# Moving waits, score banks and one step boundary of a gated cross-attention block with a ternary feed-forward

## What was changed

The list of the two banks changes: the last chunk of the values (V2) and y leave it and go to score banks 1 and 2, and Kn, a half of the keys of batch b+3, moves from the end of a step to unit 7. Two scores of the next batch but one are made at the end of a step, with their maxima, in steps whose next step is 2 to 6. DVE takes gelu's magnitude (`largest`) among the Newton steps of the next step, reads the second half of the hidden layer after `minus_max`, and normalises batch b+3 instead of b+2. ACT copies q2T after raw, takes the squares in the next step after its first exponentials, and calls gelu on two columns ahead of raw (`load_gelu`). In step 1 the magnitudes of w2 come ahead of the first exponentials, and w2 is loaded earlier. The core of the diff:

```diff
@@ -282,15 +287,15 @@
         P0_AT, STEPS_AT, P1_AT = 4, 6, 8
-        V0_AT, V1_AT, Q1T_AT, H0_AT, H1_AT, Q2T_AT = 5, 6, 8, 9, 10, 11
+        V0_AT, V1_AT, KN_AT, Q1T_AT, H0_AT, H1_AT, Q2T_AT = 5, 6, 7, 8, 9, 10, 11
         LATER = 2
-        HEADS_BY = [0, 0, 1, 2, 3, 5, 6, 7, 9, 11, 13, 16, 16]
+        HEADS_BY = [0, 0, 2, 3, 4, 5, 6, 7, 9, 11, 13, 16, 16]
...
-        EARLY, QUIET = 5, 3
+        EARLY, QUIET = 6, 1
@@ -303,16 +308,17 @@
                 self.grouped = 0 < n < NB - 1
+                self.ahead_of = 2 if 1 < n < NB - 1 else 0
                 self.up = 0 <= n - 1 < NB
...
                 self.names = [name for name, there in [
-                    ("Vb", n == 0), ("m1", n == 0), ("m0", n == -1), ("V01", n == 0), ("K0", n <= 0), ("xT", n == 0), ("xT", n == -2),
+                    ("ws1", n == 1), ("Vb", n == 0), ("m1", n == 0), ("m0", n == -1), ("V01", n == 0), ("K0", n <= 0), ("xT", n == 0), ("xT", n == -2),
                     ("Q", n == -2), ("m2", n == 0), ("K1", kqv), ("xT", kqv and n not in (-2, 0)),
                     ("Q", kqv and n != -2),
-                    ("V01", maxs and n > 0), ("m3", n == 0), ("ws1", n == 1),
-                    ("q1T", up), ("h0", up), ("h1", up), ("q2T", down), ("Kn", self.ahead), ("ws0", n == 0), ("V2", maxs and attn),
-                    ("rawT", attn), ("y", down and n < NB - 1), ("cnT", attn), ("dense", attn)] if there]
+                    ("V01", maxs and n > 0), ("m3", n == 0), ("Kn", self.ahead),
+                    ("q1T", up), ("h0", up), ("h1", up), ("q2T", down), ("ws0", n == 0),
+                    ("rawT", attn), ("cnT", attn), ("dense", attn)] if there]
                 self.v_heads = 0 if n == 0 else HEADS_BY[V1_AT + 1]
@@ -437,9 +443,13 @@
                 if b >= 0 and b + 3 < NB:
-                    before, name = (st, "Vb") if b == 0 else (STEPS[b + 1], "V2")
-                    sp.wait_ge(full[before.bank(name)], before.before(name) + 1)
+                    if b == 0:
+                        sp.wait_ge(full[st.bank("Vb")], st.before("Vb") + 1)
+                    else:
+                        sp.wait_ge(v2_full, b)
                     load_ctx(b + 3)
+                if b == 0:
+                    sp.dma_start(w2_sb[:, :, :], w2T).then_inc(s_w2, 16)
                 if st.kqv:
@@ -452,7 +462,6 @@
                     sp.dma_start(row_sb[:, R1:R1 + F], rows[R1:R1 + F].partition_broadcast(P)).then_inc(s_b1, 16)
-                    sp.dma_start(w2_sb[:, :, :], w2T).then_inc(s_w2, 16)
                 if st.down:
@@ -764,6 +774,11 @@
+            def load_gelu(b):
+                wait(act, gelu_loaded, b)
+                nc.scalar.activation(first_gelu[:, :], ones[:, 0:2], ACT.Gelu).then_inc(gelu_loaded, 1)
@@ -802,6 +817,9 @@
                     return
+                if b == 1:
+                    magnitudes(1, 0)
+                    magnitudes(1, 1)
                 for u in range(UNITS):
@@ -814,6 +832,10 @@
                         exps(b, u)
+                    if st.down and b < NB - 1 and u == 0:
+                        squares(b - 2)
+                    if b > 0 and st.ahead and u == KN_AT:
+                        k_evict(b + 3, st, "Kn")
                     if b == 0 and u == 0:
@@ -828,33 +850,36 @@
                         magnitudes(0, u - 10)
-                    if b == 1 and u in (4, 5):
-                        magnitudes(1, u - 4)
                     if st.kqv and u == (6 if b == 0 else K_AT):
...
                         q_evict(b + 2, st)
-                    if st.kqv and u == (8 if b == 0 else P0_AT):
+                    if st.kqv and u == (9 if b == 0 else P0_AT):
                         part0(b + 2, st)
-                    if st.kqv and u == (10 if b == 0 else P1_AT):
+                    if st.kqv and u == (11 if b == 0 else P1_AT):
                         part1(b + 2)
...
                         q1T_evict(st)
-                    if st.down and st.attn and u == Q2T_AT:
+                    if st.down and st.attn and not st.grouped and u == Q2T_AT:
                         q2T_evict(st)
-                if st.ahead:
+                if b == 0:
                     k_evict(b + 3, st, "Kn")
+                if st.up and b < NB - 1:
+                    load_gelu(b - 1)
                 if st.attn:
...
                                          ACT.Copy).then_inc(raw_done, 1)
+                if st.down and st.grouped:
+                    q2T_evict(st)
                 if st.up:
                     gelu(b - 1, st)
+                if b >= NB - 2:
                     squares(b - 1)
@@ -1048,19 +1085,17 @@
-                link(V.tensor_scalar(vin[:, 0:1], mvf[:, 1:2], 1.0 + EPS, EPS * EPS, ALU.mult, ALU.add), between)
+                n[0] += 1
+                V.tensor_scalar(vin[:, 0:1], mvf[:, 1:2], 1.0 + EPS, EPS * EPS, ALU.mult, ALU.add).then_inc(dve, 1)
+                between()
+                if with_down:
+                    down_stats(b - 1)
+                dv.wait_ge(dve, n[0])
...
-            def down_stats(b, with_up):
-                dv.wait_ge(sq_done, b + 1)
-                ins = V.tensor_scalar(vin[:, 1:2], ss[:, :], 1.0 / F, EPS, ALU.mult, ALU.add)
-                if not with_up:
-                    link(ins)
@@ -1089,11 +1124,19 @@
-            def result(b, st, name="y", scale=dq[:, 1:2]):
+            def step_result(b):
+                dv.wait_ge(y_full, b + 1)
+                bank = 1 if b == NB - 3 else 2
+                wait(dv, out_done[b % 2], 16 * (b // 2))
+                dv.wait_ge(xb2_ready, b + 1)
+                V.scalar_tensor_tensor(out=yo[:, b % 2], in0=ps_s[0:LQ, bank, 0:D], scalar=dq[:, 1:2], in1=xb2[:, b % 2],
+                                       op0=ALU.mult, op1=ALU.add).then_inc(y_ready, 1)
+            def result(b, st, name, scale):
                 ps = given(dv, st, name)
-                if b >= 2:
-                    dv.wait_ge(out_done[b % 2], 16 * (b // 2))
+                dv.wait_ge(out_done[b % 2], 16 * (b // 2))
+                dv.wait_ge(xb2_ready, b + 1)
                 V.scalar_tensor_tensor(out=yo[:, b % 2], in0=ps[0:LQ, 0:D], scalar=scale, in1=xb2[:, b % 2],
@@ -1180,41 +1223,46 @@
                     place[0] += 1
-                    if st.up and at_ == 0:
-                        if st.kqv:
-                            norm(b + 2)
+                    if at_ == 0:
+                        if b == 1:
+                            weight_scale(1, st)
+                        maxes(b + 1, st.ahead_of, min(early, 1))
                     elif st.up and at_ == 1:
                         centre(b - 1)
+                        maxes(b + 1, max(st.ahead_of, 1), min(early, 2))
                     elif st.up and at_ == 2:
...
-                if st.down:
-                    down_stats(b - 2, st.up)
+                    elif st.down and at_ == QUIET + EARLY:
+                        largest(b - 2)
                 if st.up:
-                    up_stats(b - 1, between)
-                if st.up or st.down:
+                    up_stats(b - 1, between, st.down)
+                if st.up:
                     scales(st.up, st.down, between)
                 done = early
-                for job, after in (("V01", st.v_heads), ("ws", HALF if b == 2 else 0), ("h0", st.heads_by(H0_AT + 1)),
-                                   ("h1", st.heads_by(H1_AT + 1)), ("", NH)):
+                for job, after in (("V01", st.v_heads), ("w0", 0), ("w1", NH - 6 if b == 2 else 0), ("h0", st.heads_by(H0_AT + 1)),
+                                   ("", NH)):
                     after = max(after, done)
...
                         values(b + 1, st, job)
-                        if b == 1:
-                            weight_scale(1, st)
-                    elif job == "ws" and b == 2:
+                    elif job == "w0" and b == 2:
                         bounded(1, 0, F)
-                    elif job in ("h0", "h1") and st.up:
-                        hidden(st, int(job[1]))
-                        if job == "h1" and b == 2:
-                            bounded(1, F, 2 * F).then_inc(w_bounded, 1)
+                    elif job == "w1" and b == 2:
+                        bounded(1, F, 2 * F).then_inc(w_bounded, 1)
+                    elif job == "h0" and st.up:
+                        hidden(st, 0)
                 if st.maxs:
                     minus_max(b + 1)
+                if st.up:
+                    hidden(st, 1)
+                if st.maxs:
+                    if st.ahead:
+                        norm(b + 3)
                     if b == 0:
@@ -1225,8 +1273,10 @@
                 if st.down and b < NB - 1:
-                    result(b - 2, st)
-                if st.up:
+                    step_result(b - 2)
+                if b + 1 < NB:
+                    maxes(b + 2, 0, STEPS[b + 3].ahead_of)
+                if st.up and b == NB - 1:
                     largest(b - 1)
@@ -1380,7 +1423,14 @@
```

(83 more changed lines are left out.)

1 line of the change is left out of this document (removed).

## The program it belongs to

```python
def bitlinear(x, w, b):
    xq = act_quant(rmsnorm(x))      # round(x * 127 / max|x|) by rows
    wq = weight_quant(w)            # round(w / mean|w|) clipped to -1..1
    return einsum("bsd,fd->bsf", xq, wq) + b

x = x + tanh(g_xattn) * dense(softmax(q(layernorm(x)) @ k(ctx).T / 4) @ v(ctx))   # 16 heads, D = 256
h = gelu(bitlinear(layernorm(x), w1, b1))                                         # F = 1024
x = x + tanh(g_ffn) * bitlinear(h, w2, b2)
```

## Where the time went without the edit

| | before |
|---|---|
| three timed runs, us | 220.95, 219.65, 215.55 |
| median, us | 219.65 |
| profiled execution, its own time, us | 216.41 |
| its span in the profile, us | 213.9 |
| mean granted TensorE clock | 0.95 |
| busy: PE, DVE, ACT, POOL | 85%, 75%, 63%, 34% |

### Profiler output for the unedited kernel

One profiled execution on the slowest core, in us unless ns is written; L12 is line 12 of the kernel. 1 busy time (PEld: TensorE's weight loads), 2 busy tenths in 40 slices (PEclk: granted clock), 3 DMA queues, 4 the chain that ended last, 5 costly groups with the idle time before them and its releaser, 6 DMA issues.

```text
span 213.9 us, 5010 instructions
## 1 busy us (share of the span) xinstructions
PE 181.0 (85%) x1847; PEld 119.0 (56%) x1855; DVE 160.8 (75%) x492; ACT 134.4 (63%) x240; POOL 73.2 (34%) x88
## 2 busy tenths in 40 slices
PE   8698998997979797789988998899878997775683
PEld 8466645465756474466646665675645564442242
DVE  3663697748967899969966996699788878449882
ACT  2225647823865967597759875987791578881430
POOL 7051444663096009511740174017411301400210
PEclk9999999679999999999999999999996999999658
DMA  5655888747355205502451145005500000000001
GB/s 160 234 149 139 233 198 293 222 133 242 126 145 140 71 3 144 144 21 72 130 146 40 59 133 153 20 3 142 142 20 3 2 4 21 3 0 0 19 0 38
DMA packets 19267, 21.11 MB, mean 99 GB/s; under 512 B 2388, under 2 KB 17172, under 8 KB 18988
## 3 DMA queue, kind: packets, MB, share of 16 engines
q1 hardware_dynamic: 18786, 20.60, 33.8%
q10 hardware_dynamic: 458, 0.20, 0.4%
HBM read 7.84 MB, written 0.82 MB: 40 GB/s over the span
## 4 chain that ended last, share of the span: by engine, by line
PE 42%; DVE 29%; issue 13%; ACT 6%; DMA 5%; SPq 2%; POOL 1%; DVEq 0%; ACTq 0%; POOLq 0%
DVE mx L957 12%; PE ps_o L1491 6%; PE ps_m L1363 5%; PE ps_m L1387 5%; PE ps_s L1411 5%; PE ps_t L1469 4%; PE ps_m L1375 3%; DMA w_sb<-wT 3%; DVE hb L1089 2%; DMA row_sb<-rows 2%; DVE va L999 2%; PE ps_m L1554 2%; PE ps_s L1672 1%; DVE x L1035 1%; PE ps_s L1425 1%
## 5 line engine op out<-in xcount | busy, mean ns | idle before, releaser
L721 ACT ACTIVATE pr<-ps_t 128x400 f32<-128x400 f32 (+1 forms) x96 | 44.2, 502 | 30.4 <-PE ps_t L1469 29.5
L957 DVE TENSOR_REDUCE mx<-ps_s 100x1 f32<-100x361 f32 x112 | 54.1, 525 | 5.7 <-PE ps_s L1411 5.2
L1411 PE MATMUL ps_s<-stk_k,stk_q 96*128 96x361 bf16 x112 | 31.1, 334 | 5.0 <-DVE mx L957 3.9
L1491 PE MATMUL ps_o<-pr,va 128*32 128x100 f32 (+1 forms) x768 | 29.6, 262 | 0.9 <-ACT pr L721 0.9
L1469 PE MATMUL ps_t<-stk_q,stk_k 98*128 98x100 bf16 x384 | 27.5, 210 | 1.4 <-ACT stk_q L747 0.8
L1469 PEld LDWEIGHTS ps_t<-stk_q,stk_k 98*128 98x128 bf16 x384 | 21.9, 99 | 8.4 <-issue 2.0
L1363 PE MATMUL ps_m<-ctx_sb,w_sb 128*128 128x361 f32 x64 | 23.8, 499 | 2.0 <-DVE hb L1089 1.7
L1387 PE MATMUL ps_m<-w_sb,ctx_sb 128*128 128x256 f32 (+1 forms) x88 | 24.3, 400 | 0.0
L582 POOL TENSOR_TENSOR xb<-x,b2g 100x256 f32<-100x256 f32 x8 | 5.9, 738 | 49.5 <-DVE mvf L1047 49.5
L1491 PEld LDWEIGHTS ps_o<-pr,va 128*32 128x32 f32 (+1 forms) x768 | 16.2, 111 | 10.8 <-issue 5.8
L1411 PEld LDWEIGHTS ps_s<-stk_k,stk_q 96*128 96x128 bf16 x112 | 10.1, 100 | 19.4 <-DVE mx L957 15.2
(11 more groups left out here) (201 smaller groups left out, 331.6 us busy)
## 6 DMA issues: line engine op xcount, KB each, us to landing
stk_k<-parts SPq DMA_DIRECT2D x42, 180.5 KB, 2.9
stk_q<-parts SPq DMA_DIRECT2D x46, 64.0 KB, 2.4
ctx_sb<-ctxT SPq DMA_DIRECT2D x8, 361.0 KB, 3.8
stk_k<-parts SPq DMA_DIRECT2D x12, 90.2 KB, 2.3
w_sb<-wT SPq DMA_DIRECT2D x4, 256.0 KB, 5.4
w_sb<-w1T SPq DMA_DIRECT2D x1, 1024.0 KB, 7.2
w_sb<-w2T SPq DMA_DIRECT2D x1, 1024.0 KB, 6.7
out<-yo SPq DMA_DIRECT2D x8, 100.0 KB
```

What stands on the lines that cost most here:

```text
L721: nc.scalar.activation(pr[0:KEYS[c], u % EXPS, :], ps_t[0:KEYS[c], u % 2, 0:G * LQ], ACT.Exp, scale=SCALE).then_inc(exp_done, 1)
L957: V.reduce_max(mx[:, s:s + 1], ps_s[0:LQ, s % 3, 0:LK], AX_X).then_inc(s_read, 1)
L1411: MM(ps_s[:, s % 3, 0:LK], stk_q[0:TR, b % RING, s, :], stk_k[0:TR, b % RING, s, :], start=True, stop=True).then_inc(s_full, 1)
L1491: last = MM(ps_o[32 * j:32 * j + 32, g * LQ:(g + 1) * LQ], va[0:KEYS[c], b % 2, c, s, :], pr[0:KEYS[c], u % EXPS, j * LQ:(j + 1) * LQ], st ...
```

## Measured

The kernel now needs 1.2% more time.

The changed kernel took 218.28 us (median of 20 runs, 215.34 to 221.53), the kernel before 218.25 us in its 20 runs. Runs of one kernel differ by several per cent with the granted TensorE clock (of the changed kernel's, those at a mean of 0.911 took 220.9 to 221.5 us, those at 0.957 and 0.958 215.3 to 215.9), so each ratio is taken over the faster runs of both kernels alone, those within 1.5% of a kernel's fastest. That ratio is 1.012 with a 95% interval of 1.007 to 1.017. So nothing was won: the medians are equal, and by the ratio about one per cent was lost.

The account below looks back on a forecast made before the run. TensorE was taken to set the pace in steady steps, so only its idle time could be won. Gains of 4.5 us (steps 1 to 5), 0.5 (step 6) and 1 (w2's magnitudes), 6 us, gave 212.0 us, range 207.0 to 217.5.

Parts of the forecast that it names:

- three idle times of TensorE in a steady step: TensorE's waits of 0.58 us (Kn's bank), 0.49 (dense product's bank) and 0.21 (normalised xn), together 1.28 us a step, would be touched.
- TensorE's busy time: In steady steps, 19.34 of 21.20 and 19.25 of 21.10 us; reordering could only win idle time, at most some 1.9 us.
- 0.9 us would stay won in each of steps 1 to 5: Of 1.28 us of TensorE waits a step, about 0.9 us was expected to stay won, 4.5 us over these steps.
- Step 6, for which 0.5 us was forecast: Step 6 has only the part where y leaves the dense product's bank; 0.5 us was expected to be won.
- Step 1's magnitudes of w2: Pieces of 1.15 and 1.04 us on step 1's chain of waits; done before the first exponentials, they should return 1 us.
- The way named for a loss: Down product waits for both ACT copies, third score for y's reading; about 1 us in seven boundaries, near 224 us; slower: 0.10.
- The base of 217.5 us: Assumed time of the kernel before, some 217.5 us, from which the 6 us forecast gain was taken.

## Afterwards

### Why the prediction was wrong

The main cause of the measured outcome, equal medians and about one per cent lost by the ratio, is that GpSimd's operations came to lie on two tiny DVE operations near the end of a step, the negations of the row maxima, for which TensorE waits. In the changed kernel these take 8.4 us in all against 2.4 us when GpSimd is kept away. With GpSimd kept away from them in all steps the kernel took 211.9 us, 0.978 of the kernel before (0.968 to 0.989); with it kept away in step 1 alone 212.0 us, beside 217.8 us for the changed kernel on the same chip. That these times are the predicted 212.0 us is luck, since the terms behind it came out otherwise. In the two profiles, both 213.9 us long, a step (from one writing of x1 to the next) moved by:

| step | forecast, us | before, us | after, us | moved, us |
|---|---|---|---|---|
| 1 | -1.9 | 21.39 | 24.24 | +2.85 |
| 2 | -0.9 | 23.38 | 23.43 | +0.05 |
| 3 | -0.9 | 21.15 | 20.09 | -1.06 |
| 4 | -0.9 | 21.15 | 20.14 | -1.01 |
| 5 | -0.9 | 19.67 | 20.09 | +0.42 |
| 6 | -0.5 | 20.99 | 19.69 | -1.30 |
| all else | 0 | 86.17 | 86.22 | +0.05 |

Step 1 alone makes 4.75 of the 6.0 us that were missed.

- The prediction added up three idle times of TensorE in a steady step, for the bank of Kn (0.58 us), for the bank of the dense product (0.49) and for the normalised x before its transpose (0.21), and let 0.9 us of them stay won. For steps 3 and 4 that was right in size, and the three waits did go. But a wait of 0.81 and 0.86 us for the negations came, and TensorE's busy time, which the prediction took as fixed, fell from 19.30 to 18.96 us, so the agreement is partly luck. With the negations free the gain is 1.5 us a step (19.62 us).
- That 0.9 us would stay won in each of steps 1 to 5: this step failed, and it carried 4.5 of the 6 us. It counted the old waits for all five steps alike, and it did not ask what the moved GpSimd addition would meet. In the trace before, step 1 has none of the three waits (dense waits 0.20 us there, for another operation), and step 5 has only 0.53 us of them. In the kernel before the addition stood at the start of a step, on the centring of x1, which it stretched from 0.34 to 0.86 us and which was not on the chain that ended last in steps 2 to 5; at the end of the step, next to a second one, it stretches both negations from 0.17 to about 0.7 us, and TensorE waits 0.86 us for them. In step 1 the maxima are ready earlier, as intended, and so arrive when a 1.9 us subtraction has just begun: the negations take 1.89 and 0.65 us, TensorE waits 2.27 us, and in two executions of the changed kernel the granted clock went to half right behind, for 6.8 and 3.4 us. Step 1 grew from 21.39 to 24.24 and 23.21 us.
- In step 2 the old waits went too, but the clamp of w2's first half, which nine of the sixteen maxima follow on DVE, took 2.61 us beside GpSimd's operations (1.66 us in the kernel before, 0.68 us alone), and TensorE waited 2.70 us for the maxima behind it. That this took the gain of step 2 is read from the trace and not shown by an experiment: the wait is 2.7 us in every variant that was run, also with the negations free.
- Step 5 was put with steps 1 to 4, although no Kn is made in it. It went from 19.67 to 20.09 us. That the changed kernel's steps 4 and 5 are equally long, with and without Kn's 1.4 us of matmuls, shows that TensorE's work alone no longer sets their pace. In step 4 the chain that ended last lies on DVE for 9.0 of 20.1 us: the Newton steps, gelu's magnitude of 1.2 us among them, the maxima and the negations. With the negations free in all steps but step 1, steps 3 to 5 are equal again, 0.5 us shorter.
- Step 6, for which 0.5 us was forecast, won 1.3 us at a granted clock of 0.92 before and 0.91 after. The runs do not show why it won more.
- Step 1's magnitudes of w2, which were to give 1 us back: they left the chain, and TensorE's wait of 1.25 us for them went. With the negations freed as well step 1 takes 21.4 to 21.9 us in executions of which 3 to 4 us ran at half clock, so a gain is likely there. A rough estimate of its size: two executions of the changed kernel differ by 1.03 us in step 1 for about 3 us more of half clock; at that rate step 1 without half clock would take about 22 us with the holds and about 20.5 without them, against 21.39 before. With the part on w2 undone the kernel took 213.6 us, because the later maxima miss the subtraction.
- The way named for a loss, the down product held by two copies on ACT, did not come about: TensorE shows no wait at that product in step 4 of the changed kernel. The loss came by another way.
- The base of 217.5 us was 0.8 us under the median of 20 runs, 218.25; that is small beside the rest.

What stays open is the half clock. The profiled executions hold about 15 to 36 us of it (the mean granted clock lies between 0.965 and 0.917; twice what it lacks of 1, times the span), at places that differ between two executions of one kernel. It was seen behind TensorE's 2.27 us wait in step 1 in two executions of the changed kernel, but not behind a wait of 1.79 us at the same place when only the two additions were held back. At like mean clocks, 0.940 to 0.951, four runs with step 1 free of GpSimd took 211.4 to 212.2 us and a fifth 215.5 us, and seven runs of the changed kernel 214.8 to 217.9 us, so the mean of the clock alone does not make the difference. But where the half clock falls matters too (the kernel before took 214.8 to 219.0 us at 0.944 and 0.945), and how much of the 5 to 6 us is the 2.3 us wait itself and how much the clock can't be told from these runs.

### What to carry to other kernels

When an operation of GpSimd is moved, look up in the timeline which DVE operations run beside its new place, and whether they read SBUF only: here 0.17 us operations waited for what was left of GpSimd's, and it mattered most at the head of a chain of short dependent steps. The trace before can already show it: the kernel before had a negation of 1.89 us in step 2 and a centring stretched to 0.86 us in seven steps. When a change makes an engine arrive earlier, ask what the other engines are doing at that earlier time. And before a gain is counted for all steps alike, check in which of them the removed wait exists: here only steps 2 to 4 had all three, and step 1 had none.

### What was not expected of the hardware

Operations of DVE on 100 rows and 16 columns took 1.87 to 1.89 us beside GpSimd's 1.92 us subtraction and 0.65 to 0.71 us beside its 0.73 us additions, while in step 1 the scaling of hb, read from PSUM, kept its 0.74 us beside the same additions. The clamp of half of w2 in step 2 is stretched too: it takes 0.68 us alone and 2.6 us beside GpSimd's operations, in every variant of the changed kernel. The Trainium skill (SBUF — State Buffer, Who interferes with whom) says that issue order decides who blocks; the rows agree for the negations, as the one that began 0.07 us behind the subtraction waited for its end.
